# The first layer's feed-forward network run chunk by chunk between the attention heads

### What does this kernel compute?

```python
x = x + tanh(g_xattn[0]) * _L0_xattn_ref(_layernorm(x), ctx_1024, ctx_1024, ...)   # 16 heads of 8 features
x = x + tanh(g_ffn[0]) * _L0_ffn_ref(_layernorm(x), ...)
x = x + tanh(g_xattn[1]) * _L1_xattn_ref(_layernorm(x), ctx_1024)
x = x + tanh(g_ffn[1]) * _L1_ffn_ref(_layernorm(x), ...)
...
def _L0_ffn_ref(xf, ...):
    logits = _gelu(xf @ router_w1 + router_b1) @ router_w2 + router_b2
    topk_p, topk_i = top_k(softmax(logits), 2)                 # 2 of 8 experts
    topk_p = topk_p / sum(topk_p)
    v, integrated = zeros_like(xf), xf
    for _ in range(2):
        ctx = concatenate([integrated, v])
        ctrl = gelu(ctx @ w1 + b1) @ w2 + b2                   # shared one, and one for each chosen expert
        a, b, g = split(ctrl, 3)
        v_next = sigmoid(a) * v - softplus(b) * (integrated - mu)
        x_next = integrated + 0.1 * sigmoid(g) * v_next        # weighted sum over shared and chosen
        halt = sigmoid(_gelu(integrated @ halt_w1 + halt_b1) @ halt_w2 + halt_b2)
        integrated, v = integrated + halt * (x_next - integrated), v + halt * (v_next - v)
    refined = _gelu(integrated @ refine_w1 + refine_b1) @ refine_w2 + refine_b2
    return xf + integration_weight * refined
```

### What does the change do?

One loop of 195 steps replaces the row of heads and the phases behind it, on every engine. Steps 0 to 127 each hold one head. Chunk c starts at step 32(c+1), when the two batches of that chunk have been attended to, and runs through 67 steps of its own, at places given by the table `AT`: routing at its steps 7 to 19, the first round at 20 to 30, the second at 34 to 49, the refining at 60 to 66. Chunk 0 thus runs between the heads of batches 2 and on, chunk 2 straddles the end of the heads, and chunk 3 starts when the last head is done. The accumulation banks are divided anew: scores by query have one pair of banks from the 33rd pair on (two before), the weighed values one bank (two before), and all of the network's results take turns in three banks, each waiting for the reader of the result three places ahead of it. Softplus is computed as an absolute value, an exponential and a logarithm on ScalarE and one operation on VectorE (before: two on each engine); the sigmoids become tanh of half the argument; all 8 copies of the choice masks per chunk are on ScalarE (before: half on VectorE). Buffers hold one chunk (or two) in place of four.

```diff
+WAVE = BC * H
+SINGLE = 4 * PAIRS
+PROJECT_AFTER = 5
+AT = {
+    "columns": (10,), "router": (11,), "logits": (12,), "routeT": (15,), "chosen": (16, 16, 16, 17, 17, 17, 18, 18), "weight": (19, 19),
+    "hidden": 5 * (20,) + 5 * (34,), "soft": (22, 23, 25, 37, 38, 40), "gate": (27, 27, 28, 30, 42, 42, 43, 45, 46, 47, 49),
+    "up": (62, 62), "refined": (63,), "columns2": (66,)}
+LAST = 67
+def wave(n):
+    return [(c, n - WAVE * (c + 1)) for c in range(NC) if 0 <= n - WAVE * (c + 1) < LAST]
+def parts_at(name, r):
+    return [i for i, at in enumerate(AT[name]) if at == r]
...
-        s1 = [(0, 1), (2, 3)]
-        s2 = [bank[4], bank[5]]
-        o = [bank[6], bank[7]]
+        s2 = [bank[2], bank[3]]
+        o = bank[4]
...
+        uses = []
+        for n in range(WAVE * NC + LAST):
+            if n % H == PROJECT_AFTER and BC < n // H <= B:
+                uses.append(("y", n // H - 1, 0))
+            for c, r in wave(n):
+                uses.extend((name, c, i) for name in AT for i in parts_at(name, r))
+        use_of = {what: n for n, what in enumerate(uses)}
+        def net_bank(name, c, i=0):
+            return bank[5 + use_of[name, c, i] % 3]
...
+        def last_read(name, c, i=0):
+            n = use_of[name, c, i]
+            if n < 2:
+                return max_done, SINGLE
+            if n == 2:
+                return x1_ready, BC
+            before_it, d, j = uses[n - 3]
+            return read_by[before_it], len(AT.get(before_it, (0,))) * d + j + 1
...
+            def mask_second(c, it):
+                m = 2 * c + it
+                pool.wait_ge(chosen_ready, 8 * (c + 1))
+                for j in range(4):
+                    pool.wait_ge(gelu_done, 5 * m + j + 1)
+                    nc.gpsimd.tensor_tensor(hidden[:, 1, j, :], unmasked[:, j, :], chosen[:, 1, j, :], ALU.mult).then_inc(masked_second, 1)
...
+                    nc.scalar.activation(shared_h[:], ps[0:96, :], ACT.Gelu, bias=sb1[:, 0:1]).then_inc(gelu_done, 1)
                     nc.scalar.preload_act_table_set("natural_log_exp_and_others")
...
+            def softplus(c, i):
+                m, k = 2 * c + i // 3, i % 3
+                if m:
+                    act.wait_ge(state_ready, m)
+                act.wait_ge(soft_psum, 3 * m + k + 1)
+                t = soft[:, k, :]
+                steps.then(nc.scalar.activation(t, net_bank("soft", c, i), ACT.Abs, bias=sb2[:, 1:2] if k == 0 else 0.0))
+                steps.wait()
+                steps.then(nc.scalar.activation(t, t, ACT.Exp, scale=-1.0))
+                steps.wait()
+                nc.scalar.activation(t, t, ACT.Ln, bias=1.0).then_inc(ln_done, 1)
...
+            def tanhs(c, i):
+                it, k = (1, i - 4) if i >= 4 else (0, i)
+                if k == 0 and 2 * c + it:
+                    act.wait_ge(state_ready, 2 * c + it)
+                if c == 0 and i == 0:
+                    act.wait_ge(biases_ready, 1)
+                if i == 10:
+                    act.wait_ge(tan_a_used, c + 1)
+                act.wait_ge(gate_psum, 11 * c + i + 1)
+                dst = (halt[:], tan_g[:, 0, :], tan_g[:, 1, :], tan_g[:, 2, :], tan_a[:, 0, :], tan_a[:, 1, :], tan_a[:, 0, :])[k]
+                bias = {0: bias_parts[:, 1:2], 1: bias_parts[:, 2:3], 4: bias_parts[:, 3:4]}.get(k, 0.0)
+                nc.scalar.activation(dst, net_bank("gate", c, i), ACT.Tanh, scale=0.5, bias=bias).then_inc(sigmoid_done, 1)
...
+            copy_maxima(0, 0)
+            copy_maxima(0, 1)
+            for n in range(WAVE * NC + LAST):
+                b, h = n // H, n % H
+                if b < B:
+                    exps(b, h)
+                    if h in MAXIMA_AFTER and b + 1 < B:
+                        copy_maxima(b + 1, MAXIMA_AFTER.index(h))
+                for c, r in wave(n):
...
+                    for i in parts_at("hidden", r):
+                        gelu(c, i)
+                    for i in parts_at("soft", r):
+                        softplus(c, i)
+                    for i in parts_at("gate", r):
+                        tanhs(c, i)
...
-                i = s1[n % 2][0]
+                i = 5 if n < SINGLE and n % 2 else 0
...
+            def mask_first(c, it):
+                m = 2 * c + it
+                dve.wait_ge(chosen_ready, 8 * (c + 1))
+                for j in range(4):
+                    dve.wait_ge(gelu_done, 5 * m + j + 1)
+                    nc.vector.tensor_tensor(hidden[:, 0, j, :], unmasked[:, j, :], chosen[:, 0, j, :], ALU.mult).then_inc(masked_first, 1)
...
+            def first_state(c):
+                xc = nx[:, c % 2, :]
+                steps.wait()
+                steps.then(nc.vector.scalar_tensor_tensor(tan_g[:, 0, :], tan_g[:, 0, :], -DT / 4, um[:], ALU.mult, ALU.mult))
+                steps.then(nc.vector.scalar_tensor_tensor(v[:], soft[:, 0, :], -0.5, um[:], ALU.mult, ALU.mult))
+                steps.wait()
+                nc.vector.tensor_tensor(xc, xc, tan_g[:, 0, :], ALU.add).then_inc(state_ready, 1)
...
+            for n in range(WAVE * NC + LAST):
+                b, h = n // H, n % H
+                if b < B and h in PAIR_AFTER:
+                    maxima_of(PAIRS * b + LEAD + PAIR_AFTER.index(h))
+                if h == 2 and 0 < b <= B:
+                    normalise(b - 1)
+                if h == 6 and 0 < b <= B:
+                    residual(b - 1)
+                for c, r in wave(n):
+                    if r == 7:
+                        first_norm(c)
+                    if r == 9:
+                        first_apply(c)
+                    if r == 13:
+                        choose_experts(c)
+                    if r == 14:
+                        weigh_choices(c)
+                    for i in parts_at("routeT", r):
+                        copy_routes(c)
+                    if r == 21:
+                        mask_first(c, 0)
+                    if r == 22:
+                        from_mu(c, 0)
+                    if r == 35:
+                        mask_first(c, 1)
+                    if r == 37:
+                        from_mu(c, 1)
+                    for i in parts_at("soft", r - 1):
+                        soft_part(c, i)
+                        if i < 3:
+                            scale_first(c, i)
+                        else:
+                            scale_second(c, i - 3)
+                    for i in parts_at("gate", r - 1):
+                        if i == 0:
+                            move_first(c)
+                        elif i < 4:
+                            gate_first(c, i - 1)
+                        elif 4 < i < 8:
+                            weigh_gate(c, i - 5)
+                        elif i >= 8:
+                            second_part(c, i - 8)
+                        if i == 3:
+                            first_state(c)
+                        if i == 10:
+                            second_state(c)
+                    if r == 60:
+                        add_base_part(c)
+                    for i in parts_at("refined", r - 1):
+                        add_refined(c)
+                    if r == 65:
+                        layer_norm_apply(2, c, xn[:, c % 2])
...
-                    pe.wait_ge(max_done, n - 1)
+                    pe.wait_ge(max_done, n - 1 if n <= SINGLE else n)
...
+            def hidden_unit(c, i):
+                it, j = i // 5, i % 5
+                if it:
+                    pe.wait_ge(state_ready, 2 * c + 1)
+                pe.wait_ge(*last_read("hidden", c, i))
+                if j < 4:
+                    w, dst = ew1[:, :, j * P:(j + 1) * P], net_bank("hidden", c, i)
+                else:
+                    w, dst = sw1, net_bank("hidden", c, i)[0:96, :]
+                last = nc.tensor.matmul(dst, w[:, 0, :], nx[:, c % 2, :], start=True, stop=not it)
+                if it:
+                    last = nc.tensor.matmul(dst, w[:, 1, :], v[:], start=False, stop=True)
+                last.then_inc(hidden_psum, 1)
...
+            def soft_part(c, i):
+                m, k = 2 * c + i // 3, i % 3
+                if k == 0:
+                    pe.wait_ge(gelu_done, 5 * m + 5)
+                if k == 1:
+                    pe.wait_ge(eb2_ready, 1)
+                    pe.wait_ge(masked_first, 4 * m + 4)
+                if k == 2:
+                    pe.wait_ge(masked_second, 4 * m + 4)
+                pe.wait_ge(*last_read("soft", c, i))
+                controller(net_bank("soft", c, i), k, 1, c).then_inc(soft_psum, 1)
+            def gate_part(c, i):
+                pe.wait_ge(*last_read("gate", c, i))
+                dst = net_bank("gate", c, i)
+                if i in (0, 4):
+                    last = nc.tensor.matmul(dst, hw2[:], shared_h[:], start=True, stop=True)
+                elif i < 8:
+                    last = controller(dst, (i - 1) % 4, 2, c)
+                else:
+                    last = controller(dst, i - 8, 0, c)
```

(206 more changed lines are left out.)

774 lines of the change are left out of this document (296 added, 478 removed).

### What does the profiler show before the change?

One profiled execution on the slowest core, in us unless ns is written; L12 is line 12 of the kernel. 1 busy time (PEld: TensorE's weight loads), 2 busy tenths in 40 slices (PEclk: granted clock), 3 DMA queues, 4 the chain that ended last, 5 costly groups with the idle time before them and its releaser, 6 DMA issues.

```text
span 715.5 us, 9536 instructions
## 1 busy us (share of the span) xinstructions
PE 563.9 (79%) x3162; PEld 337.1 (47%) x3172; DVE 426.5 (60%) x1018; ACT 291.6 (41%) x614; POOL 173.8 (24%) x186
## 2 busy tenths in 40 slices
PE   3526777777875889999999999986854479999890
PEld 2202343333343324444444444444754369989890
DVE  4957778785328475868536566666576324544443
ACT  2503655656434654444344225233521134434440
POOL 3283001010040290000760000003047613333230
PEclk9855997878577999999999999999885579999995
DMA  8598940000079000000000000032001379999966
GB/s 247 148 188 174 182 53 2 2 2 2 1 254 331 0 1 0 0 1 0 0 1 0 0 1 0 0 115 17 1 20 49 97 217 301 319 307 307 305 215 183
DMA packets 53240, 72.36 MB, mean 101 GB/s; under 512 B 11244, under 2 KB 41268, under 8 KB 52772
## 3 DMA queue, kind: packets, MB, share of 16 engines
q1 hardware_dynamic: 50200, 66.81, 33.6%
q0 software_dynamic: 2272, 4.69, 1.9%
q10 hardware_dynamic: 720, 0.27, 0.2%
HBM read 59.59 MB, written 22.08 MB: 114 GB/s over the span
## 4 chain that ended last, share of the span: by engine, by line
PE 52%; DVE 16%; DMA 10%; POOL 6%; SPq 6%; issue 5%; ACT 4%; POOLq 0%; ACTq 0%; DVEq 0%
PE psum L1412 18%; PE psum L1295 5%; DVE negmax L856 4%; PE psum L1282 3%; PE psum L1587 3%; DMA wb<-in_wall_dram 3%; POOL hidden L604 3%; PE psum L1401 3%; DMA sorted_y<-yb,xb 3%; PE psum L1403 2%; POOL sorted_x L617 2%; PE psum L1409 2%; ACT probs L661 2%; DMA ks<-stacked 2%; PE psum L1598 1%
## 5 line engine op out<-in xcount | busy, mean ns | idle before, releaser
L1412 PE MATMUL psum<-hidden,ew 128*128 128x512 f32 x320 | 143.8, 592 | 1.8 <-DVE soft L981 0.7
L856 DVE TENSOR_REDUCE negmax<-psum 128x4 f32<-128x1024 f32 x64 | 76.5, 1218 | 30.5 <-PE psum L1259 30.4
L661 ACT ACTIVATE probs<-psum 128x512 f32<-128x512 f32 x128 | 70.2, 595 | 58.8 <-PE psum L1282 58.0
L1412 PEld LDWEIGHTS psum<-hidden,ew 128*128 128x128 f32 x320 | 60.8, 190 | 69.8 <-issue 68.7
L1217 DVE SCALAR_TENSOR_TENSOR gated<-psum,wb,silu_g 128x128 f32<-128x128 f32 x156 | 43.9, 345 | 74.2 <-ACT silu_g L792 61.5
L1587 PE MATMUL psum<-xbT,wb 128*128 128x128 f32 x624 | 79.3, 282 | 4.9 <-DMA wb<-in_wall_dram 4.8
L1587 PEld LDWEIGHTS psum<-xbT,wb 128*128 128x128 f32 x624 | 75.0, 197 | 6.7 <-DMA wb<-in_wall_dram 6.7
L604 POOL TENSOR_TENSOR hidden<-unmasked,chosen 128x512 f32<-128x512 f32 x32 | 48.7, 1541 | 112.6 <-ACT unmasked L697 111.6
L792 ACT ACTIVATE silu_g<-psum,wb 128x128 f32<-128x128 f32 x156 | 44.5, 368 | 63.9 <-PE psum L1587 63.8
L1282 PE MATMUL psum<-qs,ks 50*128 50x256 bf16 x256 | 50.6, 316 | 18.2 <-ACT probs L661 14.5
L1259 PE MATMUL psum<-ks,qs 48*128 48x256 bf16 x256 | 43.6, 331 | 25.7 <-DMA ks<-stacked 13.8
(11 more groups left out here) (221 smaller groups left out, 876.1 us busy)
## 6 DMA issues: line engine op xcount, KB each, us to landing
wb<-in_wall_dram SPq DMA_DIRECT2D x39, 516.0 KB, 4.3
wb<-in_wall_dram SPq DMA_DIRECT2D x39, 256.0 KB, 4.5
sorted_x<-in_slots_dram SPq DMA_DIRECT2D x1, 9815.0 KB, 33.7
stacked<-parts SPq DMA_DIRECT2D x8, 384.0 KB, 5.1
qs<-stacked SPq DMA_DIRECT2D x8, 384.0 KB, 7.4
ks<-stacked SPq DMA_DIRECT2D x8, 384.0 KB, 9.3
xb<-sorted_x SPq DMA_DIRECT2D x39, 65.0 KB, 3.4
ctxT<-in_ctxT_dram SPq DMA_DIRECT2D x2, 1024.0 KB, 6.5
```

The source lines that it names most:

```text
L661: nc.scalar.activation(probs[:, g % 2, h % 4, :, :], s2[n % 2].rearrange("p (k q) -> p k q", k=2), ACT.Exp, scale=float(HD) ** -0.5).then_ ...
L856: nc.vector.tensor_reduce(negmax[:, p].rearrange("p h q -> p (h q)"), psum[:, i:i + 2, :].rearrange("p h (q k) -> p (h q) k", q=2), AX.X, ...
L1412: last = nc.tensor.matmul(dst, ew2[:, j, cols], hidden[:, k - 1, j, c, :], start=False, stop=(j == 3))
```

### What were the times without the change?

| | us |
|---|---|
| median of 3 runs | 719.24 (718.39 to 721.93) |
| the profiled execution, its own time | 717.5 |
| its span in the trace | 715.5 |
| busy in the span: TensorE / VectorE / ScalarE / GpSimd | 563.9 / 426.5 / 291.6 / 173.8 |

### Did it help?

Change in run time: +6.9%.

The kernel after takes 766.54 us in the median (762.08 to 770.87) against 716.85 us of the kernel before (713.67 to 721.93), 10 runs of each: 1.0688 times as long, 95% interval 1.0655 to 1.0722. The profiled execution of after spans 768.1 us, that of before 715.5.

The account below looks back on a forecast made before the run. TensorE was taken to bound 66 to 500 us: 379 us busy less 20 of slow clock, plus 9, 26 and 26 idle, gives 420 in place of 434, about 14 less: 705 us, between 680 and 738.

Parts of the forecast that it names:

- What bounds the stretch: From 66 to 500 us TensorE sets the time, busy for 379.4 of 434 us and idle for 54.6.
- Idle time comes back from the heads and the routing: Chunk networks fill TensorE's gaps among the heads (27.7 us idle); one chunk's routing (15.6 us idle) runs beside another's network.
- Slow clock comes back, 20 us: Heads (clock 0.80) and routing (0.86) would take some 27 us less at full clock; 20 counted, an estimate.
- New gaps, 61 us: New TensorE idle time from 66 us to the second layer, counted as 9, 26 and 26 us.
- The 9 us of the first 42 heads: The first 42 of 128 head steps still run alone, keeping their third of the old gaps, 9 us.
- the 26 us of the middle: Heads beside network: evenly loaded in-order engines hold each other up, 26 us of waits over nearly three periods.
- the 26 us behind the heads: Last chunk, without heads and hardly another chunk beside it: its rounds and refining form a chain, 26 us TensorE idle.
- The period of 32 steps: In the middle, heads and a chunk's network need about 89 us of TensorE, 75 of VectorE, 67 of ScalarE.
- The rival of the prediction: Middle couples worse, 60 us of waits instead of 26: stretch 454 us, kernel about 739; chance of slower 0.32.

### Why was the prediction wrong?

The prediction was 705 us, from a sum for the stretch between the input loads and the second layer: 420 us in place of 434. That stretch measured 486.4 us, 66 us above the sum. The main cause that the runs isolate is the order of the work: the two rounds of the network ran over four chunks in phases, and the change runs them chunk by chunk. With that order alone put into the kernel before, the kernel took 770.8 us in place of 714.3, and TensorE waited 14.6 us for state updates and 13.6 for gelus where it had waited none and 2.9.

- **What bounds the stretch** (TensorE): right only in part. It is the busiest engine, for 401.7 of the 486.4 us, but behind the last head it is busy for 123.7 of 161.4 us: there the steps of one chunk that wait for each other set the pace.
- **Idle time comes back from the heads and the routing**: right in kind. With the pipeline run behind all heads, with nothing interleaved, heads and network took 561.7 us in one run; interleaved they take 486.4. Interleaving is worth 75 us. But the pipeline had to be paid for first: its network alone took 405.2 us where the phases took 302, and its heads alone, with the banks divided anew and the projection written earlier, 156.5 us where they took 132. 434 plus 103 plus 24.5 less 75 is the 486.4 measured, the 75 being taken as the difference. The prediction set the gain against gaps in the new schedule and overlooked that the two rounds were 98% busy for 211 us because four chunks had independent work next to each other.
- **Slow clock comes back, 20 us** (379 us of busy time to 359): the step that failed most. The busy time rose to 401.7 us for the same matmuls, 42 us above the forecast. This term makes up 42 of the 66 us. The sum had let the clock of the heads rise to that of the network; the opposite happened. Where the two rounds alone had a mean granted clock of 1.00, heads and network together have 0.91 and the network behind the heads 0.89. After three halts of 4.2, 5.7 and 7.6 us TensorE goes on at 0.50 to 0.53, about the lower of its two levels (1.2 of 2.4 GHz). With 20 useless matmuls written into each of them the kernel was 6 us shorter, 760.6 us: the clock stayed at 1.00 behind the first two, and fell to 0.59 behind the third, of which 3.3 us stayed empty. The Trainium skill (TensorE: Matmul & The Clock Gate, Part 1) says that the array's clock is gated to half by default and that activity releases it; the trace agrees, with 0.50 behind the first halt and 1.00 where it was filled.
- **New gaps, 61 us**: the second step that failed, with the other 24 of the 66 us. They measured 84.7 us. The 9 us of the first 42 heads were 10.9, the 26 us of the middle were 36.1, the 26 us behind the heads 37.7. The prediction had counted the last chunk's own chain, but not that in program order the refining and the norm of one chunk stand ahead of the second round of the next: TensorE waited 17.5 us for that norm, in three waits of up to 7.6 us. With the norm's transposes moved four steps later the kernel took 754.0 us, 12.5 us less.
- **The period of 32 steps**: the prediction gave TensorE 89 us of work in it, VectorE 75 and ScalarE 67, and 26 us of waits over three periods, so some 98 us each, for engines so evenly loaded that they hold each other up. The periods measured 115, 107 and 95 us. The loads were not that even: over the 86 heads with network beside them TensorE was busy for 241.9 us, VectorE for 156.4 and ScalarE for 161.6, so 90, 58 and 60 us for 32 steps. The rival of the prediction, that the engines hold each other up and the kernel takes 739 us, had the right sign, and its time was too low as well, since it priced waits alone and no clock.
- **Table loads**: 40 in place of 16, each 1283 ns. Without all but two of them, with tanh for gelu and an exponential for the logarithm, the kernel (which then computes other values) took 750.4 us: 16 us of the 50, not the main cause. The Trainium skill (ScalarE activation tables: per-element evaluation and per-set limits, What a function is on this engine) gives 1283 ns for a switch between sets, as the trace has it.

What stays open: of the 103 us that the pipeline's network costs by itself, the order of the rounds accounts for 54 us in the kernel before. These 54 us hold 14 more table loads that the order brings, which no run takes apart (some 6 us, an estimate from the run without loads). The rest, with routing and refining drawn into each chunk's chain, single buffers and three shared banks, was not taken apart, and the parts need not add up. The trace of the network behind all heads only points at a place: TensorE waits there 27.5 us for the norm behind the refining and 13.0 us for the norm ahead of the routing, where the kernel before waits 7.9 us for both. Nor was it tried whether a change of banks or the earlier projection slows the heads, nor where the rest of the lost clock comes from: filling the three halts gave back 6 us.

### What carries over to other kernels?

Here a stretch in which TensorE was 98% busy at full clock owed that to independent work standing side by side in program order: ordered chunk by chunk, the same work took 54 us more. Before such a stretch is cut into a pipeline of dependent pieces to fill gaps elsewhere, read how long one piece takes alone, and count that for each piece. Price a halt of TensorE with the slow time behind it, not with its length alone, and do not count on a better clock from a schedule that adds halts. Look for waits that one piece of work puts ahead of another in program order: the norm of one chunk held up the next chunk's matmuls, and writing it four steps later was worth 12.5 us.

### What did the runs show of the hardware?

The heads by themselves ran at a mean granted clock of 0.66 with the banks divided anew and the projection written earlier, and at 0.80 before, with the same matmuls: 122.9 us busy of 156.5, in place of 104.3 of 132. TensorE stood idle for 21% of the stretch in both, and its longest wait was 2.5 us in place of 1.4, so the share of idle time does not tell what clock a stretch gets; which waits cost it the clock was not tried. And matmuls whose result nobody reads, written into three halts, shortened the kernel by 6 us: the clock stayed at 1.00 behind two of them, where it had been 0.50.
